# Deformable convolution: four PSUM copies and three of eighteen clamps move from VectorE to ScalarE

**Trace summary.** One profiled execution on the slowest core, in us unless ns is written; L12 is line 12 of the kernel. 1 busy time (PEld: TensorE's weight loads), 2 busy tenths in 40 slices (PEclk: granted clock), 3 DMA queues, 4 the chain that ended last, 5 costly groups with the idle time before them and its releaser, 6 DMA issues.

```text
span 7299.0 us, 165397 instructions
## 1 busy us (share of the span) xinstructions
PE 5395.8 (74%) x58678; PEld 3056.9 (42%) x58679; DVE 4861.1 (67%) x7377; ACT 3466.6 (47%) x5483; POOL 2349.6 (32%) x2465
## 2 busy tenths in 40 slices
PE   3488888876688888884558888886578888888400
PEld 3355555543244444442535555554234444444300
DVE  5237676766788888886416676766678888888422
ACT  1256666652255555552146666664145555555201
POOL 0137777775000000000016777777200000000160
PEclk9799999986899999997779999997689999999755
DMA  3434344432200000001534334442300000000216
GB/s 131 132 102 102 95 102 102 99 69 42 81 14 14 14 14 14 14 14 57 145 100 100 96 102 100 97 102 41 103 12 14 14 14 14 14 14 15 104 43 231
DMA packets 614688, 490.83 MB, mean 67 GB/s; under 512 B 408224, under 2 KB 531104, under 8 KB 591392
## 3 DMA queue, kind: packets, MB, share of 16 engines
q1 hardware_dynamic: 544416, 412.46, 19.9%
q0 software_dynamic: 70144, 76.69, 4.8%
HBM read 328.88 MB, written 134.81 MB: 64 GB/s over the span
## 4 chain that ended last, share of the span: by engine, by line
PE 34%; DVE 15%; issue 12%; POOL 10%; DVEq 9%; DMA 7%; ACT 6%; SPq 4%; ACTq 1%; PEldq 0%; POOLq 0%; PEld 0%
PE ps L1365 9%; POOL work L520 8%; PE ps L1297 6%; PE ps L1419 5%; DVEq L1034 3%; PE ps L1250 3%; SPq L444 2%; ACT work L724 2%; PE ps L1392 2%; POOL abuf L558 2%; DVE work L955 2%; DVE work L949 2%; DVE mx L953 2%; PE ps L1217 2%; PE ps L1402 2%
## 5 line engine op out<-in xcount | busy, mean ns | idle before, releaser
L520 POOL DMA_INDIRECT work<-kv_table,idx_st x2048 | 2040.7, 996 | 922.8 <-issue 648.5
L724 ACT ACTIVATE work<-ps 128x1024 f32<-128x1024 f32 x1152 | 1189.1, 1032 | 1222.7 <-PE ps L1419 1135.8
L1297 PE MATMUL ps<-work,bbuf 128*128 128x256 f32 x4096 | 1115.3, 399 | 289.8 <-ACT work L642 282.8
L540 POOL COPY small<-bbuf 128x512 f32 (+1 forms) x256 | 157.2, 614 | 2916.6 <-PE ps L1392 2755.7
L1033 DVE TENSOR_SCALAR work<-work 128x1024 f32<-128x1024 f32 x1152 | 795.2, 690 | 313.2 <-ACT work L724 313.1
L1297 PEld LDWEIGHTS ps<-work,bbuf 128*128 128x128 f32 x4096 | 711.1, 193 | 537.6 <-issue 454.6
L1419 PE MATMUL ps<-chan,sel 128*64 128x256 bf16 x9216 | 740.5, 284 | 257.5 <-DMA chan<-bbuf 126.5
L649 ACT ACTIVATE bbuf<-ps 128x512 f32<-128x512 f32 x1024 | 613.4, 599 | 534.7 <-PE ps L1297 490.4
L1419 PEld LDWEIGHTS ps<-chan,sel 128*64 128x64 bf16 x9216 | 421.6, 111 | 1043.8 <-ACT work L724 769.3
L1037 DVE TENSOR_TENSOR abuf<-work 128x512 f32<-128x512 f32 x1152 | 797.8, 693 | 91.2 <-issue 9.8
L1365 PE MATMUL ps<-bbuf,wgt 128*128 (+1 forms) x1152 | 700.4, 693 | 38.3 <-DVEq L268 38.3
(11 more groups left out here) (182 smaller groups left out, 7321.8 us busy)
## 6 DMA issues: line engine op xcount, KB each, us to landing
bbuf<-rows_dram SPq DMA_DIRECT2D x128, 1024.0 KB
kv_table<-work SPq DMA_DIRECT2D x32, 1024.0 KB, 4.4
bbuf<-wpos_dram SPq DMA_DIRECT2D x256, 128.0 KB
work<-kv_table,idx_st POOLq DMA_INDIRECT x2048
chan<-bbuf SPq DMA_DIRECT2D x768, 32.0 KB, 1.8
y_dram<-y_sb SPq DMA_DIRECT2D x65, 256.0 KB, 2.0
abuf<-x SPq DMA_DIRECT2D x8, 2048.0 KB, 14.0
rows_dram<-bbuf SPq DMA_DIRECT2D x32, 512.0 KB, 6.7
```

The source lines that it names most:

```text
L520: pool.indirect_dma_start(gat[:, u, s, :], None, kv_entries, bass.IndirectOffsetOnAxis(ap=idx_st[:, u, s:s + 1], axis=0))\
L724: act.activation(far[:, j % 2], ps[:, 2 + j % 2 * 2:4 + j % 2 * 2, :].rearrange("p a s -> p (a s)"), ACT.Abs).then_inc(far_ready, 1)
L1297: last = pe.matmul(ps[:, 5 + q % 2, f * UC:(f + 1) * UC], arow[:, v, (2 * q + f) * W:(2 * q + f + 1) * W], hat[:, v, 1, :], start=True, st ...
```

**Timings so far.**

- time, median of 3 runs: 7307.07 us (7300.02 to 7309.73)
- time of the profiled execution: 7300.81 us
- its span: 7299.0 us
- TensorE matmul busy: 5395.8 us (74%)
- VectorE busy: 4861.1 us (67%)
- ScalarE busy: 3466.6 us (47%)
- GpSimd busy: 2349.6 us (32%)
- shares of the chain that ended last: PE 34%, DVE 15%, issue 12%, POOL 10%, DVEq 9%, DMA 7%, ACT 6%

**Task.**

```python
x = x + window_attention(_gn(x))             # first layer, not touched by the change
x = x + _L1_conv_ref(_gn(x), ...)            # second layer: deformable 3x3 convolution, batch norm, relu

off = conv3x3(x, w_off) + b_off              # 27 channels: 18 offsets, 9 masks
mask = sigmoid(m)
py = hh - PAD + ky + dy                      # where each of the 9 taps samples
px = ww - PAD + kx + dx
val = v00 * (1 - wy_) * (1 - wx_) + v01 * (1 - wy_) * wx_ + v10 * wy_ * (1 - wx_) + v11 * wy_ * wx_
val = val * mask[:, None]
out = jnp.einsum('bckhw,ock->bohw', val, w.reshape(CHO, CHI, K * K)) + b[None, :, None, None]
```

**Patch.** ScalarE, and no longer VectorE, copies the four turned tiles of a unit out of PSUM, after the absolute value of the same step. In steps 5, 10 and 15 ScalarE follows the absolute value, after a drain, with relu(1-|d|) in place, and VectorE does no clamp there; in the other fifteen steps the clamp stays. Both halves change their sign together, so the product is the same. TensorE and the clamps wait for the absolute value as before, by a renamed semaphore; the products of the three steps wait for a new one.

```diff
+RELU = (5, 10, 15)
...
@@ ScalarE
                 def unit(n, i, u, first=False, last=False):
+                    if not first:
+                        act.wait_ge(val_mm, n * len(PAIRS))
                     for j in range(ND):
                         act.wait_ge(d_mm, n * ND + (j + 1))
                         if j or not first:
 
                             act.wait_ge(samp_ready, n * ND + (j - 1))
-                        act.activation(far[:, j % 2], ps[:, 2 + j % 2 * 2:4 + j % 2 * 2, :].rearrange("p a s -> p (a s)"),
-                                       ACT.Abs).then_inc(far_ready, 1)
+                        ins = act.activation(far[:, j % 2], ps[:, 2 + j % 2 * 2:4 + j % 2 * 2, :]
+                                             .rearrange("p a s -> p (a s)"), ACT.Abs)
+                        ins.then_inc(dist_ev, 1)
+                        if j < 4:
+                            act.wait_ge(pat_mm, n * 4 + (j + 1))
+                            act.activation(patch[:, 4 * j:4 * j + 4, :].rearrange("p q k -> p (q k)"), ps[:, 6 + j % 2, :],
+                                           ACT.Copy).then_inc(pat_ev, 1)
+                        if j in RELU:
+                            act.drain()
+                            act.activation(far[:, j % 2], far[:, j % 2], ACT.Relu, bias=1.0, scale=-1.0)\
+                               .then_inc(tents_made, 1)
                         if 4 <= j < 4 + K2:
                             act.wait_ge(mask_mm, n * K2 + (j - 3))
@@ VectorE
                     for j in range(ND):
-                        if j < 4:
-                            dve.wait_ge(pat_mm, n * 4 + (j + 1))
-                            dve.tensor_copy(patch[:, 4 * j:4 * j + 4, :].rearrange("p q k -> p (q k)"), ps[:, 6 + j % 2, :])\
-                               .then_inc(pat_ev, 1)
-
-                        dve.wait_ge(far_ready, n * ND + (j + 1))
-                        dve.tensor_scalar(far[:, j % 2], far[:, j % 2], -1.0, 0.0, ALU.add, ALU.min)
-                        dve.drain()
+                        if j in RELU:
+                            dve.wait_ge(tents_made, n * len(RELU) + (RELU.index(j) + 1))
+                        else:
+                            dve.wait_ge(dist_ev, n * ND + (j + 1))
+                            dve.tensor_scalar(far[:, j % 2], far[:, j % 2], -1.0, 0.0, ALU.add, ALU.min)
+                            dve.drain()
@@ TensorE
-                            pe.wait_ge(far_ready, n * ND + (j - 1))
+                            pe.wait_ge(dist_ev, n * ND + (j - 1))
```

More of the change, by code:

```diff
@@ L228, in program @@
         tiles_ready, pat_mm, pat_ev, mask_mm, mask_ev = (sem(n) for n in ("tiles_ready", "pat_mm", "pat_ev", "mask_mm", "mask_ev"))
-        d_mm, far_ready, samp_ready = (sem(n) for n in ("d_mm", "far_ready", "samp_ready"))
+        d_mm, dist_ev, tents_made, samp_ready = (sem(n) for n in ("d_mm", "dist_ev", "tents_made", "samp_ready"))
         val_mm, val_ev, conv_mm, y_ev, y_stat = (sem(n) for n in ("val_mm", "val_ev", "conv_mm", "y_ev", "y_stat"))
```

**After the run.** The kernel now needs 2.3% more time.

The changed kernel takes 7471.99 us (median of 4 runs, 7453.88 to 7478.07) against 7303.55 us for the kernel before on the same chip: ratio 1.0226, 95% interval 1.0205 to 1.0247, 168 us slower. The profiled execution took 7477.06 us.

A forecast was written before the change was run, and what follows sets the result against it. The prediction took TensorE to bound steps 0 to 8, then ScalarE, then VectorE. Relu delays of 1.15 + 0.55 = 1.7 us a unit, times about 63, add 107 us, giving 7412 us, between 7360 and 7445.

The forecast's parts named there:

- The copies and the clamp of step 5 gain nothing: Where TensorE sets about 2.1 us a step, removing them from VectorE gains nothing; ScalarE has some 0.45 us free per step.
- The relu of step 10 delays everything after it by about 1.15 us: ScalarE, without pause from step 10 to 13, adds a 1.06 us relu and 0.1 to 0.2 drain, delaying clamp 11 onward.
- Step 15 ends about 0.55 us later although a clamp is gone: In steps 13 to 17, VectorE-limited at 1.37 us a step, the relu chain ends about 0.55 us late against even pace.
- The working that the forecast wrote down for it: Step 15's absolute value, drain, relu and product in a row: about 1.0 + 0.15 + 1.06 + 0.69 us after product 13.
- No slack in the hand-over: From VectorE's last product through offset split and chan transfers to the next first distances, any delay passes on in full.
- In steps 0 to 8 TensorE sets a pace of about 2.1 us a step: Distances, transposes or mask sums, and offset-convolution taps run back to back on TensorE, about 2.1 us a step.
- the sum is 1.7 us a unit: Delay per convolution unit: 1.15 us from step 10 plus 0.55 from step 15, times about 63 units.
- the forecast's sum of 107: Total slowdown in the convolution stages: 1.7 us a unit times about 63 is 107 us.

**Why the prediction had the direction and two thirds of the size.**

The change moves four PSUM copies and three of eighteen clamps a unit from VectorE to ScalarE, where each clamp becomes a relu behind the absolute value. It made the kernel 168 us slower, ratio 1.0226. The forecast was 7412 us, 107 us slower, with a range that ended at 7445: right in direction, wrong in size and range. (Added to 7307 us, its 107 us give 7414; the two us change nothing.)

**The main cause** is that two of the three relus fall on ScalarE where ScalarE is in the chain that sets the pace, and that TensorE then also works longer at its lower clock, 1.2 in place of 2.4 GHz. Of the 2.85 us by which a unit grew, 1.14 is the relu of step 10, 0.59 that of step 15, and 1.12 the low clock in the steps that TensorE bounds. In what follows a unit's start is the time from its first distances to the absolute value of step 10, and the hand-over the time from its last product to the next unit's first distances.

**The copies and the clamp of step 5 gain nothing, as TensorE sets the pace there.** Right. With the copies alone moved the kernel took 0.9994 of the time before (0.9984 to 1.0004), with the copies and the relu of step 5 0.9991 (0.9982 to 1.0001). TensorE shows no gap from a unit's first distances to those of step 9.

**The relu of step 10 delays everything after it by about 1.15 us, as ScalarE works there without a pause.** Right: 2.63 us between two absolute values became 3.77. The relu took 1.057 us, and 0.09 us passed between the absolute value's end and its start. With that relu left out of the change, the stretch was 2.63 us again.

**Step 15 ends about 0.55 us later although a clamp is gone.** Right: 0.59 us, and 0.58 with the relu of step 10 left out. The working that the forecast wrote down for it, 2.90 us up to product 15 against two steps of 1.37, gives only 0.16, and for steps 16 and 17 it gave no figures. With the relu of step 10 left out, product 15 ended 0.24 us later than before; the rest came a step on, where the absolute value of step 16 stands behind the relu on ScalarE and clamp 16 waits 0.22 us for it. ScalarE's free time of 0.38 us a step could not hide the relu.

**No slack in the hand-over, so what delays the last product delays the next unit by as much.** Right: the hand-over is 10.64 us before and 10.65 after.

**In steps 0 to 8 TensorE sets a pace of about 2.1 us a step, and so the sum is 1.7 us a unit.** Here the forecast failed. It took TensorE's pace as a constant that a change to ScalarE cannot touch, and so put the granted clock at nothing in its sum. A unit begins with about 20 us that TensorE alone bounds, and it begins after TensorE has waited, first for VectorE's products with the masks and then for the transfers. The granted clock was at its lower level for 1.71 us of a unit's start before the change and for 4.25 us after it; by an estimate from these two, 2.54 us more at half speed are worth about 1.27 us, and the start grew by 1.12. The rows for this were there before. In the timeline of TensorE in the kernel before, one unit's first steps:

```profile
2417.56 2.54 PE L1449 MATMUL ps<-abuf,work 64*32 64x144 f32 x112 [2.47 <-DVE abuf L1050]
2422.49 0.63 PE L1419 MATMUL ps<-chan,sel 128*64 128x256 bf16 x8 [2.39 <-DMA chan<-bbuf]
2423.05 0.93 PE L1392 MATMUL ps<-cst,small 128*128 128x128 f32 x4
2425.61 1.06 PE L1419 MATMUL ps<-chan,sel 128*64 128x256 bf16 x8
2428.11 0.63 PE L1419 MATMUL ps<-chan,sel 128*64 128x256 bf16 x8
2428.67 0.65 PE L1392 MATMUL ps<-cst,small 128*128 128x128 f32 x4
```

The same transposes (L1392) took 0.93 us in the first step and 0.65 in the third, and by the starts of the distances (L1419) the first two steps took 3.12 and 2.50 us, not 2.1.

That the clock, and no wait or collision, lengthened the start is shown by filling TensorE's two waits in the hand-over with matmuls that nobody reads. The changed kernel fell from 1.0226 to 1.0126 of the kernel before, although it had more work; low clock in a unit's start went to 0.00 us and the start to 21.21 us. The kernel before with the same filling also had a start of 21.21 us and took 0.9967. Between these two kernels, both with a high clock at the start, the change costs 113 us, near the forecast's sum of 107, which held what the relus do and left out what the clock does. The kernel before shows the same without any filling: 30 of 60 units had no low clock in their start and took 21.21 us for it, the other 30 had 3.41 us and took 22.68.

The Trainium skill, TensorE: Matmul & The Clock Gate, section "HAM oscillation — how this bites in real kernels", tells of waits between bursts of matmuls that let the clock fall, so that each burst begins slowly; the trace of the changed kernel agrees, with transposes of 1.12 us at a unit's start against 0.66 two steps later. In the kernel before, only half of the units began slowly.

**How often a unit pays.** In the kernel before, the 30 units that began at the high clock had their low clock in the hand-over ahead of them, where it cost nothing that shows (10.61 us for a hand-over ahead of these, 10.69 ahead of the others). After the change none of the 60 units began without low clock. With the copies and the relu of step 10 alone none did either, and the start was 22.68 us on the mean, that of the slow half before; with the copies and the relus of steps 5 and 15, 12 of 60 began without. So the larger part of the 1.12 us is that every unit now pays what half of them paid, 0.74 us by an estimate from these starts, and the rest that the whole change makes low clock in the start longer still.

**What stays open** is why the low clock falls where it does. A longer wait in the hand-over is not needed for it: with the copies and the relu of step 10 alone, TensorE waited 4.55 us a unit there against 4.48 before, and the low clock of a whole unit still went from 3.53 to 6.93 us. That kernel has longer units (47.94 against 46.04 us) and longer waits of TensorE at steps 11 to 17 (2.55 against 1.54 us a unit). Which of these decides where the clock falls was not tried.

**What to carry to other kernels.**

Work that moves from a busy engine to an idle-looking one has to be placed step by step: the same relu cost nothing in a step where TensorE set the pace, 1.14 us where ScalarE worked without a pause, and 0.59 where it stood in a chain of three engines, though ScalarE was busy only 47% of the span. When TensorE waits once or more in every pass of a loop, compare the durations of the same matmuls early and late in the pass: if they differ, its pace is not a constant, and a small delay elsewhere can cost again as low clock. Compare several passes too, as in the kernel before half of the passes began slowly and half did not, and a single pass or a mean hides that. Spare matmuls in the waits tell how much of the time that is.

**What the runs showed of the hardware that was not expected.**

**The clock's price depends on where its low stretches fall, and the waits alone do not explain that.** Averages of low clock a unit were 3.5 us in the kernel before, with the copies alone and with the copies and the relu of step 5, 5.05 without the relu of step 10, 6.93 with the copies and that relu alone, and 8.58 with the whole change. Matmuls that nobody reads, about 2.8 us in each of two waits a unit, took it to zero in the kernel before (granted clock 0.96 to 1.00) and made that kernel 0.33% faster with more work in it. In the changed kernel with the same filling 2.05 us a unit stayed low, around steps 13 to 15, behind the wait for step 11's absolute value, which was not filled.

**VectorE and GpSimd got in each other's way, at no cost.** With the copies gone from VectorE, its work in steps 0 and 1 can fall on GpSimd's copy of the next pixel tile. The timeline of the changed kernel:

```profile
2407.21 0.69 DVE L1043 TENSOR_SCALAR work<-work 128x1024 f32<-128x1024 f32 x1 [1.97 <-ACT work L727]
2407.33 1.05 POOL L541 COPY small<-bbuf 128x512 f32 x1 [2.63 <-PE ps L1402]
2407.98 0.94 DVE L1047 TENSOR_TENSOR abuf<-work 128x512 f32<-128x512 f32 x1
2409.59 0.61 POOL L541 COPY small<-bbuf 128x512 f32 x1 [1.22 <-PE ps L1402]
2409.94 0.81 DVE L1043 TENSOR_SCALAR work<-work 128x1024 f32<-128x1024 f32 x1 [1.02 <-ACT work L727]
2410.83 0.69 DVE L1047 TENSOR_TENSOR abuf<-work 128x512 f32<-128x512 f32 x1
```

In the first of these steps the clamp (L1043) was running when the copy began and the product (L1047) started before the copy ended: the copy took 1.05 us and the product 0.94. In the next step the copy began ahead of the clamp: it took 0.61 us, the clamp 0.81 and the product 0.69. So it is in the whole convolution: 68 copies began behind a clamp and took 1.10 us on the mean, 184 began ahead of it and took 0.61. The first kind goes with the low clock: over 2000 to 3300 us GpSimd's copies took 735 ns on the mean in the changed kernel, but 614 before and 614 again with the change and TensorE's waits filled. The Trainium skill, SBUF — State Buffer, section "Who interferes with whom", says that a VectorE instruction with two SBUF inputs contends with a GpSimd instruction that reads SBUF; the product's 0.94 us beside the copy fits that. How much of the copy's extra 0.44 us is the clamp's and how much the product's no run separates. TensorE had no gap in these steps, so the collision was not on the path.
